# A graph layer on one core: edge counts in destination order, a sort of sources only, paired edge tiles, and outputs written over x

### What does this kernel compute?

```python
# x [50000, 256] f32; src, dst [12500], dst sorted; edge_type [12500] in 0..7; W [8, 256, 256]; W_root [256, 256]
h = jnp.maximum(_layernorm(x, axis=-1), 0.0)
seg = dst * 8 + edge_type
sums = segment_sum(h[src], seg, num_segments=n * 8)
cnt = segment_sum(ones, seg, num_segments=n * 8)
mean = (sums / jnp.maximum(cnt, 1.0)[:, None]).reshape(n, 8, 256)
x = x + relu(jnp.einsum('nri,rio->no', mean, W) + h @ W_root + bias)
```

### Which lines change?

- The ranking by type that the sort needs is spread over four new dense steps (PRE) ahead of SORT; MSG has 18 steps of 6 edge tiles, LINK 6 steps, ROOT 31. The split and unsplit dense pairs are as many as before.
- The sort's matmul carries the sources alone, 108 columns; before, it carried sources and a key of type and destination in 224. A quarter of the masks is built by VectorE.
- The number of edges with the same destination and type is counted in destination order by forward and backward scans over blocks of 127 edges, in small tasks on VectorE among the MSG steps. The weight goes into the AGG selection matrix and no longer into the message.
- Edge tiles go in pairs through normalise, transpose, copy, product and finish. The h and hT rings go from 4 to 2 buffers.
- The dense output is written over x in a ring of 9 buffers (before: 8 for x and 2 for the output), and the next x is loaded once the store has landed. Messages are likewise written over the gathered rows, so a gather waits for the store of the slot's messages.
- The bias is split in parts on VectorE, the first x and W_root are loaded from ScalarE's queue.

```diff
-UNROLL = 4
-XRING = 8
 DENSE, PAIRS = 4, 2
-EDGE = 4
+XRING = 9
+MSLOTS, MTILES = 5, 6
+ASLOTS, ATILES = 4, 4
+PRE, SORT, LINK, MSG, BRIDGE, AGG, ROOT = range(7)
-SPLIT = {SORT: (1,), MSG: (2, 5), BRIDGE: (0, 1), AGG: (0, 1, 2, 3, 4, 5), ROOT: (0, 1)}
-ORDERS = {MSG: ((None, 0), (None, 1), (0, None), (None, 2), (None, 3), (1, None)),
-          AGG: ((0, None), (None, 0), (None, 1), (1, None), (None, 2), (None, 3))}
+ORDER = {MSG: "EDEDE", AGG: "EDED"}
+SPLIT = {PRE: (), SORT: (1,), LINK: (0, 1), MSG: (0, 1), BRIDGE: (0, 1), AGG: (0, 1), ROOT: (0, 1)}
+PRE_STEPS, LINK_STEPS, BRIDGE_STEPS = 4, 6, 4
...
-                MM(psR[:, 0:2 * TEVEN], lanes[:, b % SORT_RING, :],
-                   tiles2[:, b % SORT_RING, :, :].rearrange("p a q -> p (a q)"),
+                MM(psR[:, 0:TILES], lanes[:, b % RING, :], tiles1[:, b % RING, :],
                    start=(b == 0), stop=(b == BLOCKS - 1)).then_inc(s_perm, 1)
...
-                V.tensor_tensor(batch(c)[1], q, over_tiles(colq, c), ALU.is_equal).then_inc(s_hot, 1)
-                V.tensor_tensor(into_src, into_key, over_tiles(cols_, c), ALU.mult)
-                V.tensor_tensor(into_key, into_key, over_tiles(colk, c), ALU.mult).then_inc(s_tile, 1)
+                    if lanes_on_dve(c):
+                        V.tensor_scalar(lanes[:, b % RING, :], iota_f[:, :], coll[:, b:b + 1], None, ALU.is_equal)
+                    ins = V.tensor_scalar(tiles1[:, b % RING, :], iota_f[:, 0:TILES], colq[:, b:b + 1], cols_[:, b:b + 1],
+                                          ALU.is_equal, ALU.mult)
+                ins.then_inc(s_tile, 1)
...
+            first_tasks = (take_types, rank_types, type_starts, places, own_places, take_sources, split_places, take_columns)
...
-            links = (take_keys, run_lengths, join_runs, run_weights)
+            msg_tasks = {0: take_destinations, 1: destination_rows, 2: destination_columns, 3: same_rows,
+                         4: forward_runs, 5: backward_runs, 6: run_ends, 7: join_blocks, 8: forward_joined,
+                         9: backward_joined, 10: own_counts, 11: weights, 12: take_weights, 13: steps_needed}
...
-                V.tensor_tensor(smat[u % 2][:, :, :], smat[u % 2][:, :, :], d,
-                                ALU.is_equal).then_inc(s_ready, 1)
+                    ins = V.tensor_scalar(smat[st.nth % 2][:, k, :], smat[st.nth % 2][:, k, :], cold[:, b:b + 1],
+                                          wcol[:, b:b + 1], ALU.is_equal, ALU.mult)
+                ins.then_inc(s_ready, 1)
...
-                            dve.wait_ge(x_out[old.slot], old.use(16, 16))
-                    V.scalar_tensor_tensor(out=xout[u % 2][:, 2 * pair:2 * pair + 2, :], in0=psO[v][:, :, :],
-                                           scalar=0.0, in1=xin[st.xslot][:, 2 * pair:2 * pair + 2, :],
-                                           op0=ALU.max, op1=ALU.add).then_inc(fin, 1)
+                    rows2 = xr[st.xslot][:, 2 * j.pair:2 * j.pair + 2, :]
+                    V.scalar_tensor_tensor(out=rows2, in0=psO[v][:, :, :], scalar=0.0, in1=rows2,
+                                           op0=ALU.max, op1=ALU.add).then_inc(fin_d, 1)
...
-                    V.tensor_scalar(mbuf[u][:, edge, :], psO[v][:, 0, :],
-                                    wcol[:, bass.ds(st.nth(EDGE, edge), 1)], None, ALU.mult).then_inc(fin, 1)
+                    V.tensor_copy(edge_x(st, j.pair), psO[v][:, :, :]).then_inc(fin_e, 1)
...
+            def relay(st):
+                sp.wait_ge(x_out[st.xslot], st.x_landed)
+                sp.sem_inc(rows_out, 1)
+                if st.s + XRING < STEPS:
+                    load_x(st.s + XRING)
...
+            for s in range(MSG0, BRIDGE0):
+                st = pl.step(s)
+                wait(pool, m_out[st.slot], 16 * st.turn)
+                gather_x(st)
```

More of the change, by code:

```diff
@@ L42, in wait, with __init__ @@
 def wait(eng, sem, value):
-    if not isinstance(value, int) or value > 0:
+    if value > 0:
         eng.wait_ge(sem, value)
+class Job:
+    def __init__(self, n, step, pair, dense, number, k, split):
+        self.n, self.step, self.pair, self.dense, self.split, self.k = n, step, pair, dense, split, k
+        self.d = number if dense else None
+        self.e = None if dense else number
+        self.agg = not dense and step.kind == AGG
+        self.tile = None if dense else step.nth * step.edge_tiles + 2 * pair
+class Step:
+    def __init__(self, plan, s):
+        self.s = s
+        self.kind = max(k for k in range(7) if plan.first[k] <= s)
+        self.nth = s - plan.first[self.kind]
+        self.xslot, self.x_landed = s % XRING, 16 * (s // XRING + 1)
+        self.edge_tiles = {MSG: MTILES, AGG: ATILES}.get(self.kind, 0)
+        self.tiles = DENSE + self.edge_tiles
+        ring = {MSG: MSLOTS, AGG: ASLOTS}.get(self.kind, 1)
+        self.slot, self.turn = self.nth % ring, self.nth // ring
+        self.gx = MTILES * self.slot if self.kind == MSG else AGG_X[self.slot]
+        self.gm = AGG_M[self.slot % ASLOTS]
 class Plan:
@@ L64, in __init__ @@
         self.first = [sum(lengths[:k]) for k in range(len(lengths) + 1)]
[L66 to L155, removed]
@@ L158, in run_steps @@
-def run_steps(plan, body):
-    for s in range(plan.STEPS):
-        body(Step(plan, s))
+        self.steps = [Step(self, s) for s in range(self.STEPS)]
+        self.jobs, dense, edges, split = [], 0, 0, 0
+        for st in self.steps:
+            st.jobs, count = [], [0, 0]
+            for c in ORDER.get(st.kind, "DD"):
+                is_dense = c == "D"
+                pair = count[is_dense]
+                count[is_dense] += 1
+                halves = pair in SPLIT[st.kind] if is_dense else st.kind == AGG
+                j = Job(len(self.jobs), st, pair, is_dense, dense if is_dense else edges, split, halves)
+                dense, edges, split = dense + is_dense, edges + (not is_dense), split + halves
+                st.jobs.append(j)
+                self.jobs.append(j)
@@ L328, in build @@
         prods = sem("prods")
-        fin = sem("fin")
+        joins = sem("joins")
+        fin_d = sem("fin_d")
+        fin_e = sem("fin_e")
         s_dst = sem("s_dst")
         s_dsts = sem("s_dsts")
-        d_in = [sem(f"d_in{u}") for u in range(UNROLL)]
+        d_in = [sem(f"d_in{u}") for u in range(2)]
         s_ready = sem("s_ready")
@@ new lines, in relay @@
+                if st.s + XRING < STEPS:
+                    load_x(st.s + XRING)
+            for st in pl.steps:
+                sp.wait_ge(fin_d, PAIRS * (st.s + 1))
+                if st.s == STEPS - 1:
+                    relay(pl.step(st.s - 1))
+                sp.dma_start(node_rows(out, st), flat(xr[st.xslot])).then_inc(x_out[st.xslot], 16)
+                if st.kind == MSG:
+                    sp.wait_ge(fin_e, last_edge(st))
+                    sp.dma_start(msgs[st.nth * MTILES * P:(st.nth + 1) * MTILES * P, :].rearrange("(k p) f -> p k f", k=MTILES),
+                                 gs[:, st.gx:st.gx + MTILES, :]).then_inc(m_out[st.slot], 16)
+                if st.s == MSG0 + 1:
+                    sp.wait_ge(s_dst, 1)
+                    sp.dma_start(dsts[:, :], rowe[:, :]).then_inc(s_dsts, 16)
+                if st.s == BRIDGE0:
@@ L477, in gather_x @@
             def gather_x(st):
-                for k in range(EDGE):
-                    c = st.nth(EDGE, k if st.kind == MSG else TILES + k)
-                    nc.gpsimd.indirect_dma_start(
-                        out=xg[st.slot][:, k, :], out_offset=None, in_=x[:, :],
-                        in_offset=bass.IndirectOffsetOnAxis(ap=gidx[:, c:c + 1], axis=0)).then_inc(g_in[st.slot], 16)
+                into = g_in if st.kind == MSG else a_in
+                first = 0 if st.kind == MSG else TILES
@@ L485, in gather_m @@
+                for k in range(st.edge_tiles):
+                    c = first + st.nth * st.edge_tiles + k
+                    G.indirect_dma_start(
+                        out=gs[:, st.gx + k, :], out_offset=None, in_=x[:, :],
+                        in_offset=bass.IndirectOffsetOnAxis(ap=gidx[:, c:c + 1], axis=0)).then_inc(into[st.slot], 16)
             def gather_m(st):
-                for k in range(EDGE):
-                    c = st.nth(EDGE, k)
-                    nc.gpsimd.indirect_dma_start(
-                        out=mbuf[st.slot][:, k, :], out_offset=None, in_=msgs[:, :],
+                for k in range(ATILES):
+                    c = st.nth * ATILES + k
+                    G.indirect_dma_start(
+                        out=gs[:, st.gm + k, :], out_offset=None, in_=msgs[:, :],
@@ new lines, in _ @@
+            pool.wait_ge(s_turned, 3)
+            for t, under in enumerate(((3,), (4,), (), (0,))):
+                for u, count in stores_in(under):
+                    pool.wait_ge(m_out[u], count)
+                pool.sem_inc(fetches, 1)
+                gather_x(pl.step(AGG0 + t))
+            for u, count in stores_in((1, 2)):
```

(214 more changed lines are left out.)

895 lines of the change are left out of this document (355 added, 540 removed).

### What did one profiled run look like?

The page is one execution under the profiler, slowest core; times in us unless marked ns, Lnnn a source line. Parts: engine busy times, 40 slices in busy tenths (PEclk is TensorE's granted clock), DMA queues, the critical chain, the costliest instruction groups (busy, mean ns, idle before and its releaser), DMA issues.

```text
span 801.0 us, 16960 instructions
## 1 busy us (share of the span) xinstructions
PE 736.5 (92%) x5231; PEld 682.9 (85%) x5231; DVE 662.3 (83%) x1406; ACT 541.3 (68%) x1203; POOL 488.2 (61%) x540
## 2 busy tenths in 40 slices
PE   0399999899999999999899999999999999999991
PEld 0299997789999999999789999999899999888890
DVE  4888978988888888877888888888888879888890
ACT  0244434678878887887667788777777787667670
POOL 5499976343443444443657777777777776666621
PEclk9999999999999999999999999999999999999996
DMA  5333446577777777797977777777777768999841
GB/s 206 133 97 114 124 140 224 178 250 244 234 269 235 243 267 230 252 234 251 324 222 230 234 238 237 234 236 235 231 229 227 230 206 271 301 293 311 281 167 73
DMA packets 68493, 178.93 MB, mean 223 GB/s; under 512 B 10589, under 2 KB 27128, under 8 KB 68406
## 3 DMA queue, kind: packets, MB, share of 16 engines
q1 hardware_dynamic: 48870, 126.05, 48.7%
q0 software_dynamic: 19536, 51.79, 20.8%
HBM read 100.82 MB, written 78.56 MB: 224 GB/s over the span
## 4 chain that ended last, share of the span: by engine, by line
PE 67%; DMA 15%; DVE 11%; issue 3%; ACT 1%; SPq 1%; POOL 1%; DVEq 0%; POOLq 0%; ACTq 0%
PE psO L1057 23%; PE psT L1019 12%; PE psO L1061 10%; DMA out_dram<-xout 10%; PE psO L1071 8%; PE psR L976 5%; PE psO L1076 5%; PE psO L1042 3%; DVE xout L873 3%; DMA smat<-dsts 3%; DVE raw L635 2%; DVE hT_b L855 1%; DMA xg<-in_x_dram,gidx 1%; PE psO L1065 1%; ACT h L551 1%
## 5 line engine op out<-in xcount | busy, mean ns | idle before, releaser
L481 POOL DMA_INDIRECT xg<-in_x_dram,gidx x208 | 197.5, 949 | 184.5 <-DVE xout L873 106.8
L551 ACT ACTIVATE h<-xin,nmean,rstd 128x256 f32<-128x256 f32 x392 | 212.3, 590 | 47.7 <-DVE nmean L646 45.3
L1019 PE MATMUL psT<-ident,h 128*128 128x128 f32 x1200 | 197.7, 273 | 2.0 <-ACT h L551 1.1
L561 ACT ACTIVATE hT_a<-psT 128x512 fp32r<-128x512 f32 (+1 forms) x278 | 142.3, 512 | 68.2 <-PE psT L1019 64.9
L873 DVE SCALAR_TENSOR_TENSOR xout<-psO,xin 128x512 f32<-128x512 f32 x196 | 134.7, 687 | 55.7 <-PE psO L1057 38.9
L1019 PEld LDWEIGHTS psT<-ident,h 128*128 128x128 f32 x1200 | 149.8, 141 | 25.4 <-ACT h L551 1.8
L855 DVE TENSOR_TENSOR hT_b<-psT,hT_a 128x512 fp32r<-128x512 f32 (+1 forms) x278 | 162.9, 586 | 5.5 <-ACT hT_a L561 5.1
L1057 PE MATMUL psO<-wr_a,hT_a 128*128 128x256 f32 x712 | 147.1, 329 | 0.0
L521 POOL DMA_INDIRECT out_dram<-orow,oidx x99 | 97.8, 988 | 64.9 <-issue 39.6
L635 DVE BATCH_NORM_STATS2 raw<-xin 128x6 f32<-128x512 f32 x196 | 132.6, 696 | 0.0
L546 ACT ACTIVATE h<-xg,nmean,rstd 128x256 f32<-128x256 f32 x208 | 122.9, 591 | 4.5 <-DVE nmean L646 4.5
(11 more groups left out here) (184 smaller groups left out, 904.1 us busy)
## 6 DMA issues: line engine op xcount, KB each, us to landing
xin<-in_x_dram SPq DMA_DIRECT2D x98, 512.0 KB, 4.6
out_dram<-xout SPq DMA_DIRECT2D x98, 512.0 KB, 5.5
msgs<-mbuf SPq DMA_DIRECT2D x27, 512.0 KB, 6.6
smat<-dsts SPq DMA_DIRECT2D x25, 256.0 KB, 5.4
xg<-in_x_dram,gidx POOLq DMA_INDIRECT x208, 4.5
w_sb<-in_L_gnn_W_dram SPq DMA_DIRECT2D x2, 1024.0 KB, 13.3
mbuf<-msgs,midx POOLq DMA_INDIRECT x100, 5.5
out_dram<-orow,oidx POOLq DMA_INDIRECT x99
```

Of the source, the lines that this page charges most:

```text
L481: nc.gpsimd.indirect_dma_start(out=xg[st.slot][:, k, :], out_offset=None, in_=x[:, :], in_offset=bass.IndirectOffsetOnAxis(ap=gidx[:, c:c ...
L551: ins = nc.scalar.activation(h[v][:, c, :], xin[st.xslot][:, t, :], ACT.Relu, scale=rstd[u][:, t:t + 1], bias=nmean[u][:, t:t + 1])
L561: nc.scalar.activation(into[v][:, 0:n, :], psT[v % 2][:, 0:n, :], ACT.Copy).then_inc(hT_ready, 1)
L1019: ins = nc.tensor.transpose(psT[v % 2][:, t * KC + k, :], h[v][:, t, k * P:(k + 1) * P], ident[:, :])
```

### How fast was the old version?

| | before |
|---|---|
| median of 3 runs | 804.0 us |
| profiled execution, its own time | 802.79 us |
| its span | 801.0 us |
| TensorE matmuls busy | 736.5 us (92%) |
| VectorE busy | 662.3 us (83%) |
| ScalarE busy | 541.3 us (68%) |
| GpSimd busy | 488.2 us (61%) |
| DMA | 178.93 MB, mean 223 GB/s |

### Faster or slower?

New time over old: 0.947, so faster.

The kernel after takes 761.62 us (median of 4 runs, 760.55 to 762.09) against 803.65 us before on the same chip: a ratio of 0.947, 95% interval 0.9429 to 0.9511. The time lies inside the forecast range, 11.6 us above the forecast of 750.

A forecast was written before the change was run, and what follows sets the result against it. The prediction took TensorE to bound the kernel from 36.75 us, after waiting for VectorE's edge preparation. Its terms gave 804 less 47 plus 8, 765 us; TensorE's work by stage gave nearer 740; it settled at 750, range 735 to 770.

The forecast's parts named there:

- TensorE sets the time, and pairing edge tiles gives it nothing: Steady stages: TensorE bounds the time at 2.08 us per split dense pair; pairing edge tiles should give TensorE nothing there.
- The front: Before the sort: four dense steps run while edges are ranked; sort starts at about 39 us, gaining about 17 us.
- The sort: Sort matmul cut from 224 to 108 columns: half of 37.8 us, about 18 us, goes if GpSimd and VectorE keep up.
- The 2 us for VectorE: In the sort: steps bound by VectorE were counted as a loss of 2 us.
- The steps that link the sort to the messages: Stage after the sort, some 27 us for work worth 17 to 19: without run-length chains about 8 us come back.
- The stores: Kernel's end: writing over x removes VectorE's 9.5 us wait for output stores; counted as 4 us, DMA being near 90% busy.
- The counts and the waiting gathers: Message steps: count chains on VectorE and gathers waiting for their slot's message store were counted as a 6 us loss.
- The strongest way to the slow side: Gathers waiting for message stores in each of 13 reuses stall TensorE 5 us each: about 815 us; slower given 0.05.
- The middle between two sums: Whole kernel: terms summed to 765 us, TensorE's work stage by stage gave nearer 740; the forecast settled between, at 750.

### Why the forecast held, and which of its terms were off

**The cause of the outcome.** The kernel went from 803.65 to 761.62 us because of three stages: the front (the sort starts 1.5 us later with four dense steps done, worth 17.5 us), the sort (17.2 us less for the same ten steps) and the dense steps at the end, where nothing waits for a store any more (31 in the time of 28, worth 12.1 us). The message steps, which now do the counting, gave 9.8 us back. Each was moved by itself in the kernel after: sort columns back to 216, 775.45 us; ranking back ahead of the dense steps, 769.56; counts left out, 749.71; and in the kernel before, the store alone put ahead of the load, 785.5 against 800.38.

**TensorE sets the time, and pairing edge tiles gives it nothing.** Right. A split dense pair took 2.08 us and takes 2.09; in the aggregation steps a dense pair with its two edge tiles took 5.03 us and takes 5.06.

**The front, forecast about 17 us, with the sort starting at 39 us behind four dense steps: 17.5.** Right: the sort starts at 38.25 us. About half of it is overlap: with the ranking put back in series the kernel took 7.9 us longer.

**The sort, forecast 18 less 2 for VectorE: 17.2, of which 16.0 in the steady steps (8.25 to 6.65 us each).** Right in size, in part by luck. TensorE's time did not halve with the columns: five matmuls went from 1.89 to about 1.09 us (half of what a step lost, taken off), 58% of the time for 48% of the columns. The 2 us for VectorE did not come, as TensorE was busy throughout the 65.39 us of the stage; the two misses cancelled. And the reason was incomplete. I counted TensorE's columns and made the masks a condition that a split between GpSimd and VectorE would meet. In fact GpSimd stood at the limit too: its masks ran from 32.4 us to 115 us without a pause, at a mean of 846 ns between 45 and 100 us. The columns halved alone in the kernel before gained about 3 us (796.95 against 800.38) and TensorE waited for masks. The split was not what lifted that limit: with all masks back on GpSimd the new kernel took 761.76 us. What lifted it, as far as the traces tell, is that VectorE no longer runs the operations that combine two arrays in SBUF while the masks are built: a mask took 597 ns beside none of them and about 1,024 ns beside one; now its median is 598 ns and its longest 702. (That is a count in one trace, repeated in a second; no run removed these operations by themselves.) The Trainium skill, "SBUF — State Buffer", section "Who interferes with whom", says that a VectorE instruction with two SBUF inputs contends with a GpSimd instruction that reads SBUF. The trace agrees, with these 597 and 1,024 ns. A two-fold limit needs both cures: either alone gives a fraction. With the new kernel's quick masks and 216 columns again the sort took 79.81 us, against 65.40 with both cures and 84.89 before.

**The steps that link the sort to the messages, forecast 8 us: 3.1.** Mis-sized. I took away the chains of run lengths and let the six new steps run at TensorE's pace, 25.1 us. They took 30.1, with VectorE busy for 29.76: about 23.4 of dense work (six times the 3.9 of a dense step at the end), and on top of it 3.8 for statistics of edge tiles to come and 1.5 for the types of the tiles. That is read from busy times; no run moved this work. About 1.5 us of the loss before was a stretch at half the clock.

**The stores, forecast 4 us: 12.1.** Mis-sized, and credited to the wrong part. I counted 9.5 us of waits as half recoverable, since DMA was about 90% busy. DMA is no less busy now (85% over the last dense steps against 80% before, 292 GB/s against 269) and yet TensorE runs at full pace, because nothing waits for a store. Too few output buffers were not the fault: the old kernel issued each step's load of x just ahead of its store, on one queue, and the store landed after 6.7 us. The two lines exchanged, it landed after 4.4 us and the last 28 steps took 118.77 us instead of 129.14, with the output buffers kept. So 10.4 of the 12.1 us are the order's; much of the rest is two edge tiles that the count by stages puts into the dense steps before. Writing over x forces that order, since a load cannot go until the store has landed. The Trainium skill, "DMA: Bandwidth & Descriptors", section "Two DMAs through the same engine are not ordered", says that the descriptors of one queue of a DMA engine start in order. The 6.7 and 4.4 us agree with a store that starts behind the load.

**The counts and the waiting gathers, forecast a loss of 6 us: 9.8, all of it the counts.** Without them the message steps took 191.40 us instead of 202.70, with TensorE busy for 190.99. Scans of about 2 us stand in VectorE's order ahead of statistics that ScalarE needs, and TensorE waited 9.9 us in eight places for ScalarE's copies; without the counts it waited 0.4. The strongest way to the slow side, gathers that wait for the store of their messages, did not happen at all, though GpSimd waited 57 us for those stores: the gathered rows were there early enough.

**The middle between two sums.** The terms summed to 765 us; TensorE's work taken stage by stage gave 740, and I settled at 750. The first was the better, 3.4 us from the measured time, but by luck: its terms were off by +8.1 us (the stores), +1.2 (the sort), +0.5 (the front), -4.9 (the link steps) and -3.8 (the counts), and these cancel to about 1 us. The second let every stage run at TensorE's pace, and three do not: the link steps lose 5.0 us, the message steps and the bridge behind them 15.2. Those 20.2 us put 740 at 760, and the measured time is 761.62. The step to 750 had no working of its own.

### What carries over to other kernels?

When a stage shows two engines without a pause, halving the work of one may give little (3 of 17 us here): look for what stretches the other one's operations, in the spread between their median and their mean. Issue what somebody waits for soon ahead of what is wanted many steps later; two lines exchanged were worth 14.9 us here. A small task of 2 us placed in an engine's order ahead of something that a third engine waits for cost TensorE about a microsecond each time here, though that engine was busy only 79% of the stage.

### What did the runs show that I had not expected?

GpSimd's 128x128 f32 mask has two prices: 597 ns on average (42 masks), and about 1,024 ns where it overlapped one of VectorE's operations on two arrays in SBUF (58 masks). Beside VectorE operations that take one array and per-partition scalars it stays at 598 to 604 ns in the median.

A store of 512 KB lands in 6.7 us behind a load of the same size and in 4.4 us ahead of it, at nearly the same DMA load (269 and 289 GB/s).
